# A block of modulation, linear attention and FFN on one core: FFN in two passes, eight scan tiles moved behind it, output projection by output block, backward scans over the forward sums

### What does this kernel compute?

```python
# B=4 batches, T=512 positions, C=512 channels; 16 heads of 128; FFN width 2048
def mod(r, f, w, u, time_emb):                       # used twice, k = v = f
    tf = sigmoid(sum(time_emb)); decay = exp(-exp(w)) * (0.5 + 0.5 * tf)
    ek = exp(min(f, 30)); ekv = ek * f
    nf, df = forward scans of ekv, ek:  a = a * decay + input
    nb, db = the same scans, from the last position to the first
    euk = exp(min(u + f, 30))
    return sigmoid(r) * (nf + nb - ekv + euk * f) / max(df + db - ek + euk, 1e-8) * (0.8 + 0.2 * tf)

def attn(x):            # 16 heads, 4 segments of 128 per batch here: (q,k,v) = x @ Wq, Wk, Wv
    # per segment: causal softmax(q k^T) v, joined with sigma(q) mem / (sigma(q) z), delta update of mem
    return joined @ Wo

def ffn(z):
    h = silu(z @ W1.T) * (z @ W3.T)
    return fwht(h) @ W2.T

x1 = x + attn(mod(x, f, w, u, cond))
out = x1 + ffn(mod(x1, f, w2, u2, cond))
```

### What does the change do?

The scan: the sum of forward and backward part, `nf + decay * nb[next]` then `+ euv`, took two additions on two results of separate scans over the inputs. Now the backward scan runs over the result of the forward scan (`nf[::-1]`, started from its last value times a factor, `ni`, `di`), and its result times `1 - decay^2` (`gain`) is the two-sided sum, so one operation adds `euv`. For the first four tiles the second addition was on GpSimd (`add_u`) and is now on VectorE too.

The eight tiles of batches 2 and 3 of the second modulation (`NA` = 24 on) leave the attention rounds. Their steps, and the multiplication by the sigmoid of x1 that follows, are dealt out behind the units of the FFN (`FSTEPS`, `FROOM`). The FFN takes batches 0 and 1 through all eight groups first, then batches 2 and 3; each weight of the FFN is loaded and split twice, and the high part of all of them is now made by ScalarE. The first two gate products of unit 1 stand ahead of the last output projection. The output projection finishes one block of 128 output channels after another, so VectorE adds them one by one. The portions in the attention rounds are smaller.

```diff
-TILES = [(i, b, c) for i, b in ((0, 0), (0, 1), (1, 0), (0, 2), (1, 1), (0, 3), (1, 2), (1, 3)) for c in range(NC)]
+TILES = [(i, b, c) for i, b, cs in ((0, 0, (0, 1, 2, 3)), (0, 1, (0, 1, 2, 3)), (1, 0, (0, 1, 2, 3)),
+                                    (0, 2, (0, 1, 2, 3)), (1, 1, (0, 1)), (0, 3, (0, 1, 2, 3)), (1, 1, (2, 3)),
+                                    (1, 2, (0, 1, 2, 3)), (1, 3, (0, 1, 2, 3))) for c in cs]
 NT = len(TILES)
+NA = 24
...
-SCAN = (("nf", 1200), ("nb", 1200), ("df", 1200), ("db", 1200), ("er", 0), ("mn", 420), ("n1", 740), ("n2", 680),
-        ("ek", 0), ("d1", 740), ("d2", 680), ("mu", 490), ("ekv", 0), ("d3", 690), ("eu", 0), ("rc0", 900),
+SCAN = (("df", 1200), ("nf", 1200), ("er", 0), ("di", 80), ("ni", 80), ("db", 1200), ("mn", 420), ("nb", 1200),
+        ("ek", 0), ("d2", 740), ("n2", 740), ("mu", 490), ("ekv", 0), ("d3", 690), ("eu", 0), ("rc0", 900),
         ("rc1", 900), ("euv", 0), ("rc2", 900), ("rc3", 900), ("oy", 740), ("yh", 0))
...
-STEPS = [(name, t, cost) for t in range(4, NT) for name, cost in SCAN]
+STEPS = [(name, t, cost) for t in range(4, NA) for name, cost in SCAN]
...
-ROOM = (1300, 1500, 1700, 2100, 1500, 1100, 1300, 1500)
-BURST_ROOM = (1200, 1400, 2200, 5500, 3600, 4800, 2900, 9000)
+ROOM = (700, 1000, 1000, 1400, 900, 700, 900, 1000)
+BURST_ROOM = (700, 900, 2200, 4500, 3600, 4800, 2900, 4400)
...
+                if name == "z0" and i == 1 and n < NN - 1:
                     break
...
+LATE = (("zload", 0), ("zsig", 0), ("zt", 690), ("zh", 0), ("zl", 690))
+FSTEPS = [(name, t, cost) for t in range(NA, NT) for name, cost in SCAN + LATE]
+FROOM = (1400, 1400, 1900, 1900)
+LAST_ROOM = (3500, 3500, 3500, 3500)
+
+
+def shared_out_ffn():
+
+    upto, at, left = {}, 0, 0
+    for u in range(17):
+        for k in range(4):
+            left = min(left, 0) + (FROOM if u else LAST_ROOM)[k]
+            while at < len(FSTEPS) and left > 0:
+                left -= FSTEPS[at][2]
+                at += 1
+            upto[u, k] = at
+    assert at == len(FSTEPS)
+    return upto
...
-    for g in range(1, NG):
+    for g in range(1, 2 * NG):
...
-    return STREAM[i][0] in "ovk" or i < 3
+    return STREAM[i][0] in "ovk132" or i < 3
...
-        ffn = [(g, b) for g in range(NG) for b in range(NB)]
+
+
+        ffn = [(NG * half + g, b) for half in range(2) for g in range(NG) for b in (2 * half, 2 * half + 1)]
...
+        downs = [Y[0], Y[1], Z[0], Z[1]]
+
+        def bank_of(u, k):
+
+            return ([X[0], X[1], G[0], G[1]] if u == 1 else [G[0], G[1], X[0], X[1]])[k]
...
-            def wo(m, i):
-
-                at = PLACE["o", 8 * m + i]
-                hi, lo = ring(at)
-                wait_split(w, at)
-                if i == 0:
+            def wo(m, dc):
+
+                if dc == 0:
                     w.wait_ge(a_at, 8 * m + 8)
                     w.wait_ge(v_al, 8 * m + 8)
-                    if m < 7:
-                        w.wait_ge(a_v, 2 * (4 * m + 5))
-                    else:
-                        w.wait_ge(v_f3, 2)
-                for dc in range(NC):
-                    out = G[dc // 2][:, 256 * (dc % 2):256 * (dc % 2) + 256]
-                    for jj in range(2):
-                        cols = slice(512 * jj + 128 * dc, 512 * jj + 128 * dc + 128)
-                        k = three(out, hi[:, cols], lo[:, cols], ah[:, 2 * i + jj, :], al[:, 2 * i + jj, :],
-                                  i == 0 and dc % 2 == 0 and jj == 0, i == 7 and jj == 1, True)
-                k.then_inc(pe_o, 1)
+                if dc >= 2:
+                    w.wait_ge(v_xb, 4 * m + dc - 1)
+                elif m < 7:
+                    w.wait_ge(a_v, 2 * (4 * m + 5) + dc - 1)
+                else:
+                    w.wait_ge(v_f3, 2)
+                for half in range(2):
+                    at = PLACE["o", 8 * m + 2 * dc + half]
+                    hi, lo = ring(at)
+                    wait_split(w, at)
+                    for r in range(8):
+                        cols = slice(128 * r, 128 * r + 128)
+                        k = three(G[dc % 2][:, 0:256], hi[:, cols], lo[:, cols], ah[:, 8 * half + r, :],
+                                  al[:, 8 * half + r, :], half == 0 and r == 0, half == 1 and r == 7)
+                    k.then_inc(pe_o, 1)
...
-            for i in range(8):
-                wo(7, i)
-
-
-            for u in range(NU + 1):
-                if 0 < u < NU:
+            w.wait_ge(v_jn, 8 * NN)
+            up(1, 0, "1", bank_of(1, 0))
+            up(1, 0, "3", bank_of(1, 1))
+            for dc in range(NC):
+                wo(7, dc)
+
+
+            for u in range(1, NU + 1):
+                if u < NU:
                     for k, (j, kind) in enumerate(((0, "1"), (0, "3"), (1, "1"), (1, "3"))):
-                        bank = gates[(8 * u + k) % 8]
-                        if u == 1 and k == 0:
-                            w.wait_ge(v_xb, 32)
-                        if u > 1:
+                        if u == 1:
+                            if k < 2:
+                                continue
+                            w.wait_ge(v_xb, 29 + k)
+                        elif u == 2:
+                            w.wait_ge(v_f3, 4)
+                        else:
                             w.wait_ge(v_f1 if kind == "1" else v_f3, 2 * (u - 1) + j + 1)
-                        up(u, j, kind, bank)
-                if u > 0:
-                    g = ffn[u - 1][0]
-                    i = PLACE["2", g]
-                    hi, lo = ring(i)
-                    o = (u - 1) % 2
-                    wait_split(w, i)
-                    w.wait_ge(a_hh, 2 * u)
-                    w.wait_ge(p_hl, 2 * u)
-                    for dc in range(NC):
-                        bank = gates[4 + dc]
-                        if u == 1:
-                            w.wait_ge(v_al, 2 * NN)
-                            w.wait_ge(v_t2, 6 * NN)
-                        else:
-                            w.wait_ge(v_x, 4 * (u - 2) + dc + 1)
-                        for j in range(2):
-                            cols = slice(512 * j + 128 * dc, 512 * j + 128 * dc + 128)
-                            m = three(bank[:, :], hi[:, cols], lo[:, cols], hh[o][:, j, :], hl[o][:, j, :],
-                                      j == 0, j == 1)
-                        m.then_inc(pe_2, 1)
+                        up(u, j, kind, bank_of(u, k))
+                g = ffn[u - 1][0]
+                i = PLACE["2", g]
+                hi, lo = ring(i)
+                o = (u - 1) % 2
+                wait_split(w, i)
+                w.wait_ge(a_hh, 2 * u)
+                w.wait_ge(p_hl, 2 * u)
+                for dc in range(NC):
+                    if u == 1:
+                        w.wait_ge(v_al, 2 * NN)
+                        w.wait_ge(v_t2, 6 * NN)
+                    else:
+                        w.wait_ge(v_x, 4 * (u - 2) + dc + 1)
+                    for j in range(2):
+                        cols = slice(512 * j + 128 * dc, 512 * j + 128 * dc + 128)
+                        m = three(downs[dc][:, :], hi[:, cols], lo[:, cols], hh[o][:, j, :], hl[o][:, j, :],
+                                  j == 0, j == 1)
+                    m.then_inc(pe_2, 1)
...
+                gn, end = gain[:, b, i, c:c + 1], ends[:, 0, b, i, c:c + 1]
+                if name == "df":
+                    w.wait_ge(a_ek, t + 1)
+                    w.wait_ge(v_c, 7 if t < 4 else 10)
+                    w.wait_ge(v_oy, t - 1 if t < 4 else t)
+                    e.tensor_tensor_scan(df, db, ek_of(t)[:, :], 0.0, ALU.mult, ALU.add).then_inc(v_df, 1)
+                elif name == "nf":
                     w.wait_ge(p_ekv, t + 1)
-                    w.wait_ge(v_c, 13)
-                    w.wait_ge(v_oy, t - 1 if t < 4 else t)
-                    e.tensor_tensor_scan(nf, db, EKV[:, :], 0.0, ALU.mult, ALU.add).then_inc(v_nf, 1)
+                    e.tensor_tensor_scan(nf, db, ekv_of(t)[:, :], 0.0, ALU.mult, ALU.add).then_inc(v_nf, 1)
+                elif name == "di":
+                    w.wait_ge(v_df, t + 1)
+                    w.wait_ge(v_c, 14)
+                    w.wait_ge(v_db, t)
+                    e.tensor_scalar(last[:, 0:1], df[:, T - 1:T], end, None, ALU.mult).then_inc(v_di, 1)
+                elif name == "ni":
+                    w.wait_ge(v_nf, t + 1)
+                    w.wait_ge(v_nb, t)
+                    e.tensor_scalar(last[:, 1:2], nf[:, T - 1:T], end, None, ALU.mult).then_inc(v_ni, 1)
+                elif name == "db":
+                    w.wait_ge(v_di, t + 1)
+                    e.tensor_tensor_scan(dbk[:, ::-1], db, df[:, ::-1], last[:, 0:1], ALU.mult,
+                                         ALU.add).then_inc(v_db, 1)
                 elif name == "nb":
-                    e.tensor_tensor_scan(nbk[:, T - 1::-1], db, EKV[:, ::-1], 0.0, ALU.mult, ALU.add).then_inc(v_nb, 1)
-                elif name == "df":
```

(158 more changed lines are left out.)

363 lines of the change are left out of this document (191 added, 172 removed).

### What does the profiler show before the change?

How to read it: one execution, slowest core, us unless ns; L and a number is a source line. 1 busy time by engine, 2 the same in 40 slices (tenths; PEclk the granted TensorE clock), 3 DMA queues, 4 the chain that set the end, 5 groups by cost and what they waited for, 6 DMA issues and landing times.

```text
span 1800.3 us, 26602 instructions
## 1 busy us (share of the span) xinstructions
PE 1608.2 (89%) x9696; PEld 1422.9 (79%) x9696; DVE 1176.1 (65%) x2672; ACT 654.2 (36%) x1491; POOL 529.4 (29%) x418
## 2 busy tenths in 40 slices
PE   0488987998998998999999899968799999999999
PEld 0377876897887988888889889857588888888887
DVE  8789977997897588997996785633333333333333
ACT  2255625543543452552552543562211111111111
POOL 6466584222211113211120010121243333323411
PEclk9789998999999999999999999989999999999999
DMA  3185575466336447427527367354610000000002
GB/s 102 59 289 186 189 278 204 173 219 232 137 128 251 151 148 257 159 103 273 173 85 299 141 217 288 104 172 174 229 38 24 24 24 24 24 24 24 13 0 94
DMA packets 101697, 258.08 MB, mean 143 GB/s; under 512 B 10768, under 2 KB 27584, under 8 KB 100928
## 3 DMA queue, kind: packets, MB, share of 16 engines
q1 hardware_dynamic: 82992, 229.12, 35.2%
q10 hardware_dynamic: 18576, 27.27, 5.0%
HBM read 206.00 MB, written 50.35 MB: 142 GB/s over the span
## 4 chain that ended last, share of the span: by engine, by line
PE 66%; DVE 20%; issue 5%; DMA 4%; ACT 2%; SPq 1%; POOL 1%; ACTq 0%; DVEq 0%; POOLq 0%
PE psG L375 12%; PE psG L377 11%; PE psG L376 11%; PE psX L375 3%; PE psX L377 3%; PE psX L376 3%; PE psX L529 2%; PE psZ L510 2%; PE psX L482 2%; DVE S L822 2%; DVE DBK L762 2%; PE psY L375 2%; PE psY L377 2%; PE psY L376 2%; PE psZ L375 2%
## 5 line engine op out<-in xcount | busy, mean ns | idle before, releaser
L375 PE MATMUL psG<-yh,wh 128*128 128x512 f32 x632 | 260.8, 413 | 23.2 <-DVE xb L897 12.0
L377 PE MATMUL psG<-yh,wl 128*128 128x512 f32 x632 | 250.8, 397 | 0.0
L376 PE MATMUL psG<-yl,wh 128*128 128x512 f32 x632 | 249.8, 395 | 0.0
L375 PE MATMUL psG<-wh,yh 128*128 128x256 f32 x512 | 155.3, 303 | 49.9 <-POOL yl L1454 49.9
L1482 POOL TENSOR_TENSOR vs<-v,omb 128x512 f32<-128x512 f32 x64 | 91.2, 1446 | 366.9 <-PE psX L529 362.4
L1490 POOL TENSOR_TENSOR hl<-sg,hh 128x512 fp32r<-128x512 f32 x64 | 82.9, 1295 | 340.0 <-ACT hh L1270 340.0
L1419 POOL TENSOR_TENSOR wl<-stage,wh 128x512 fp32r<-128x512 f32 x112 | 159.1, 1430 | 63.8 <-ACT wh L1068 58.7
L375 PEld LDWEIGHTS psG<-yh,wh 128*128 128x128 f32 x632 | 121.4, 192 | 46.2 <-issue 18.5
L375 PE MATMUL psG<-ah,wh 128*128 128x256 f32 x512 | 145.7, 285 | 4.2 <-DVE al L876 2.4
L376 PE MATMUL psG<-wl,yh 128*128 128x256 f32 x512 | 147.9, 289 | 0.0
L377 PE MATMUL psG<-wh,yl 128*128 128x256 f32 x512 | 147.5, 288 | 0.0
(11 more groups left out here) (185 smaller groups left out, 4228.3 us busy)
## 6 DMA issues: line engine op xcount, KB each, us to landing
wh<-high_o SPq DMA_DIRECT2D x56, 512.0 KB, 4.7
wl<-low_o SPq DMA_DIRECT2D x56, 512.0 KB, 6.3
wh<-high_v SPq DMA_DIRECT2D x24, 512.0 KB, 4.9
wl<-low_v SPq DMA_DIRECT2D x24, 512.0 KB, 6.3
wh<-high_k SPq DMA_DIRECT2D x24, 512.0 KB, 4.7
wl<-low_k SPq DMA_DIRECT2D x24, 512.0 KB, 6.2
wh<-high_q SPq DMA_DIRECT2D x24, 512.0 KB, 4.8
wl<-low_q SPq DMA_DIRECT2D x24, 512.0 KB, 5.9
```

The costliest lines, as they stand in the source:

```text
L375: e.matmul(out, lh, rh, start=first, stop=False, skip_group_check=check)
L376: e.matmul(out, lh, rl, start=False, stop=False, skip_group_check=check)
L377: return e.matmul(out, ll, rh, start=False, stop=last, skip_group_check=check)
```

### What were the times without the change?

| | before |
|---|---|
| time, median of 3 runs | 1800.83 us (1797.23 to 1801.3) |
| the profiled execution: time, span | 1802.12 us, 1800.3 us |
| granted TensorE clock over the span | 0.972 |
| busy: TensorE, VectorE, ScalarE, GpSimd | 1608.2, 1176.1, 654.2, 529.4 us |
| TensorE idle and granted clock, 90 to 200 us | 15.0 us, 0.95 |
| 200 to 400, 400 to 600 us | 23.8 us, 0.95; 19.0 us, 0.97 |
| 600 to 800, 800 to 1000 us | 10.0 us, 0.99; 15.6 us, 0.99 |
| 1000 to 1100, 1100 to 1200 us | 3.2 us, 1.00; 7.2 us, 1.00 |
| 1200 to 1270, 1270 to 1350 us (attention ends, FFN begins) | 22.0 us, 0.87; 7.7 us, 0.94 |
| VectorE busy, 90 to 1100 us | 845.9 us |
| VectorE busy in each 100 us of the FFN | 33.1 to 34.5 us |
| VectorE time of all scan steps of one tile of the second modulation, the sum of their mean times (four reciprocals counted) | 15.9 us |

### What happened to the run time?

The kernel now needs 4.6% less time.

| | before | after |
|---|---|---|
| time, median of 4 runs | 1801.07 us | 1718.54 us (1718.19 to 1720.67) |
| ratio to the kernel before | 1 | 0.9542, 95% interval 0.9530 to 0.9553 |
| span of the profiled execution | 1800.3 us | 1716.6 us |
| TensorE busy, idle, from 90 to 1100 us | 923.5, 86.5 us | 984.0, 26.0 us |
| VectorE busy from 90 to 1100 us | 845.9 us | 746.5 us |

What follows compares the result with a forecast made beforehand. TensorE was taken as the limit only in part in attention, where it waits on VectorE, and wholly in the FFN. From 1800.8 us, 68 us of gains less 5 us lost gave about 1738 us, range 1700 to 1778.

Steps and rivals of the forecast that it cites:

- the change of stages: Between 1200 and 1350 us TensorE idles 30 us; gate matmuls placed ahead and the later second modulation should return 20 us.
- the attention term: From 90 to 1200 us, TensorE's 94 us idle and some 25 us of reduced clock: 45 us expected back.
- VectorE's relief: Between 90 and 1100 us, eight scan tiles (127 us) and additions leave: 160 of VectorE's roughly 850 us.
- One addition less in each sum: Twenty tiles behind the attention loop: one addition fewer in each of two sums, less two tiny scalings, some 35 us of VectorE.
- ScalarE has room for more splits: Second FFN pass: splits double on GpSimd and ScalarE, which were said to have room; no time of its own.
- The start gains 2 to 3 us: First four tiles: 2 to 3 us gained, as GpSimd's additions leave their chain.
- The FFN loses 5 us to gates that stand behind scans: FFN: VectorE rises to about 80 of 100 us in the first half; gates or sums behind 1.7 us scans cost 5 us.
- The way to a slower kernel: First half of FFN: tile chains block gates, some 5 us in each of sixteen units; near 1840 us, slower 0.07.

### Why was the prediction right, and where it was off?

Predicted were 1738 us with a range of 1700 to 1778, faster; measured were 1718.54 us. The direction held, and so did the mechanism in attention, where the gain is; one step, the change of stages, failed, and one term came out for another reason. That the total came within 20 us is partly luck: the attention term was 34 us too low and that of the change of stages 16 us too high.

The main cause of the 82.5 us: while attention runs, less VectorE work stands in each round between its operations. The steps dealt out behind an ordinary round shrank from about 12 to 7.6 us nominal, and the last portion behind a burst (a round that also holds an output projection) from 9.0 to 4.4 us. The changed kernel with just the old portion sizes put back took 1764.5 us, which gives back 44 to 46 us with the same total work. The portions can be small because eight of the 28 dealt-out tiles are gone from the stage and each tile is cheaper: the small portions hold some 358 us nominal in the 32 rounds of attention (each round takes two heads of one batch); the steps left are 317 us, those before were 450.

1. **Attention gives back 45 us.** Between the first and the last round it was 78.7 us. This term was mis-sized. VectorE's relief was forecast as 160 us and is 143.5 between these rounds (900.3 to 756.8 us), so it isn't the relief that was sized wrong, but what it returns. TensorE's idle time there fell by 61.8 us (93.0 to 31.2), and the same 7011 matmuls took 16.9 us less busy time at a clock of 0.99 instead of 0.98. Of the wait for VectorE's updates of the attention memory, 34.1 us, 3.2 are left; the wait at the score matmuls, 21.2 us in these rounds, is gone. The prediction took VectorE's relief as a whole and expected about half of the idle time and slow clock back. It should have asked what each wait hung on. The scores' wait hung on ScalarE, whose queue held an exponential that waited for the long last portion on VectorE: rounds after bursts took 33 to 36 us, where TensorE alone needs 26.3. With nothing but that portion cut from 9.0 to 4.4 us and spread over other rounds the kernel before took 1784.4 instead of 1802.6 us. There the wait at the scores fell from 31.6 to 6.4 us, far more than by the share that was cut. The clock belongs to the same term: in round 9 of the kernel before TensorE waited 5.36 us; up to 428.50 us, ahead of the wait, the granted clock was 1.00, and from 433.90 to 437.00 us, right after it, 0.50 (1.2 instead of 2.4 GHz), and eight score matmuls took 2.05 us instead of 1.06. The Trainium skill, "TensorE: Matmul & The Clock Gate", section "Part 1: The HAM clock gate", has these two levels, the lower one behind idleness; by that rule, the trace agrees (0.50 behind the wait).

2. **One addition less in each sum.** About 35 us of VectorE work was predicted for 20 tiles; the changed kernel with the old scans put back from the fifth tile on had 28.6 us more VectorE work from round 0 to round 31 and was 13 to 15 us slower, all in attention. The step was right in kind and somewhat high in size: the two small scalings took 0.2 us each, 8 us over 20 tiles.

3. **The change of stages returns 20 us.** Up to the down products of FFN unit 1 (a unit is one batch with one group of 256 hidden channels) it returned 3.6 us: 16.9 us ahead of those of unit 0, where waits of 10.4 us for the last round's scores and of 6.4 us for the last output projection's sums are gone and one of 6.8 us is new, and then 13.3 us were lost again. This step failed. It counted the matmuls that were put ahead, not what ScalarE's queue holds in front of the sigmoid of unit 1, and it said that ScalarE has room for more splits. It has room on average; here TensorE waited 18.7 us for a gate whose sigmoid stood behind the splits of the next group's weights, and these behind the sigmoid for the first of the eight moved tiles, whose x1 is written, read back and lands at 1191.4 us. With that load of x1 moved behind these gates the wait was still 14.4 us and the span 5.4 us shorter, so the moved tile explains about 4 us of the wait. In that run ScalarE waited 9.46 us for the weights themselves, whose loads stand in SyncE's queue behind loads of x that wait for x1 to be written; what another order there would return is not shown.

4. **The start gains 2 to 3 us.** It was 5.2 us (89.6 to 84.4), twice the term; TensorE's waits there for the low part of the first tiles fell by 6.2 us (49.9 to 43.7). That it comes from GpSimd's additions was not tried by itself.

5. **The FFN loses 5 us to gates that stand behind scans.** From unit 1's down products to the end it lost 3.8 us, nearly the number, but for another reason, so the agreement is luck. VectorE was at 82% in the first half, as forecast, and TensorE never waited for it. Its matmuls are slower: a unit takes 16.8 us in the second half, 0.34 more than before, as the z tiles of batches 2 and 3 and the hidden tiles moved to addresses at odd multiples of 32 bytes; over 16 units that is 5.4 us, and about 2 us came back between the down products of units 1 and 2 (18.56 us before, 16.51 after). With a small tensor made 32 bytes longer, and nothing else changed, all units took 16.32 us and the kernel 1708.6 us. The kernel before shows the effect only in small (389 to 391 ns for a matmul that streams z of batches 0 and 1, 392 to 394 for batches 2 and 3); that it would grow could be seen in the full diff, which adds three small tensors (`gain`, `ends`, `last`) ahead of the large tiles.

6. **The way to a slower kernel**, late chains that block the gates for 5 us in each of sixteen units, happened once and in part, at the change of stages (4 of the 18.7 us), and in no later unit.

The output projection by output block had no term of its own; its wait for the sums (12.0 us) was among those listed. With the old order put back the kernel took 1729.2 us, so it is worth 8 to 11 us, nearly all in the bursts. The three parts (portions 44 to 46, scans 13 to 15, projection 8 to 11 us) were each undone alone and need not add up; the move of the tiles without any of the others was not run.

### What carries over to other kernels?

When work of a second stage is dealt out between the operations of a first, measure a round in which nothing is dealt out (26.3 us here) and compare every other with it; the excess shows which portion is too long. In these runs the size of a portion at a sensitive place cost more than the total: 18 us and 44 to 46 us by sizes alone, with equal work. An engine with much idle time can still delay another by the order of its queue: ScalarE and SyncE did so at the change of stages. A wait named "issue" at a matmul can hang on a third engine: follow the queue of the engine that copies its operand, back to what that queue was held by. After any change of the allocation, look at the duration of an undisturbed matmul before and after: small tensors ahead of large tiles can shift all their addresses.

### What did the runs show of the hardware that was not expected?

In these runs the pace of back-to-back matmuls that stream 512 columns of fp32r depends on the address at which the moving tile starts. Spacing is the length of an FFN unit over its 72 matmuls: 226.7 ns (16.32 us) with all moving tiles at multiples of 128 bytes, 229.2 ns (16.50 us) in the kernel before with z and hidden tiles at odd multiples of 64 (batch 2), and 233.3 ns (16.80 us) with them at odd multiples of 32. The granted clock was 1.00 in all three. The duration in the rows follows: 389 ns, 392 to 394 ns and 396 ns. In the changed kernel both kinds stand side by side from 1300 to 1380 us, 389 ns for the tiles at multiples of 128 and 396 ns for those at odd multiples of 32. Other steps than these three were not measured. The bursts, whose output projection streams 256 columns, did not gain from the shift (49.2 us after the shift in most of them, 48.9 before it).

The Trainium skill, "SBUF — State Buffer", section "Operand start alignment", asks that an operand start at a multiple of its element size, 4 bytes for fp32. All kernels here satisfy it; the 2.9% between 226.7 and 233.3 ns is what the addresses did to the speed in these runs.
